# Decoder layer on 8 cores: the next head's queries taken ahead of its keys in projection, rotation and split

### Which function is being tuned?

```python
def attn(x, Wq, Wk, Wv, Wo):                   # 16 heads of 128
    q, k, v = split_heads(x @ Wq), split_heads(x @ Wk), split_heads(x @ Wv)
    q, k = apply_rope(q, cos, sin), apply_rope(k, cos, sin)
    scores = einsum('bhqd,bhkd->bhqk', q, k) / sqrt(128)
    scores = where(causal, NEG_INF, scores)
    return merge_heads(softmax(scores) @ v) @ Wo
x = x + attn(layernorm(x), Wq, Wk, Wv, Wo)
x = x + xattn(layernorm(x), ctx, ...)          # softmax(q k^T) of a 512 x 256 context, applied to x
x = x + ffn(layernorm(x), ...)                 # gelu-gated, 4-bit weights with scales, width 4096
```

### What was edited?

In each pass of the loop the queries of head s+1 come ahead of its keys: on TensorE in the projections, on VectorE in the sine and cosine products, the swap, the sum and the low part, on ScalarE in the high part. No instruction is added, removed or resized. Head 0, ahead of the loop, already had its queries first.

```diff
@@ tensor
                 scores(s)
+                project(s + 1, 0)
                 project(s + 1, 1)
-                project(s + 1, 0)
                 if s in VALUES:
                     values(*VALUES[s])
@@ scalar
                 if s in VALUES:
+                    hi_of_qk(s + 1, 0)
                     hi_of_qk(s + 1, 1)
-                    hi_of_qk(s + 1, 0)
                     copy_values(*VALUES[s])
                     copy_probs(s)
                 else:
                     copy_probs(s)
+                    hi_of_qk(s + 1, 0)
                     hi_of_qk(s + 1, 1)
-                    hi_of_qk(s + 1, 0)
@@ vector
                 if s + 1 < H:
+                    sine_and_cosine(s + 1, 0)
                     sine_and_cosine(s + 1, 1)
-                    sine_and_cosine(s + 1, 0)
+                    swap_pairs(s + 1, 0)
                     swap_pairs(s + 1, 1)
-                    swap_pairs(s + 1, 0)
+                    rotate(s + 1, 0)
                     rotate(s + 1, 1)
-                    rotate(s + 1, 0)
+                    lo_of_qk(s + 1, 0)
                     lo_of_qk(s + 1, 1)
-                    lo_of_qk(s + 1, 0)
```

### What did one profiled run look like?

The page is one execution under the profiler, slowest core; times in us unless marked ns, Lnnn a source line. Parts: engine busy times, 40 slices in busy tenths (PEclk is TensorE's granted clock), DMA queues, the critical chain, the costliest instruction groups (busy, mean ns, idle before and its releaser), DMA issues.

```text
span 430.1 us, 5954 instructions; the slowest of 8 cores (425.1 to 430.1 us)
## 1 busy us (share of the span) xinstructions
PE 372.3 (87%) x2114; PEld 317.8 (74%) x2114; DVE 352.9 (82%) x612; ACT 197.9 (46%) x329; POOL 208.5 (48%) x100
## 2 busy tenths in 40 slices
PE   8599899999999999997798957769876776987697
PEld 4288688888888888886677946768775676877595
DVE  1988597778777797985688699999999999999932
ACT  1456535555546457653352454455533435553230
POOL 0337244444344335451220556776666677766661
PEclk9989899999999999998899988998898899889899
DMA  7963534433611132433200565545445564451001
GB/s 187 257 179 92 153 99 84 113 93 96 203 57 50 57 134 76 145 100 109 62 2 0 109 163 147 146 78 133 118 121 139 149 131 121 105 125 57 1 2 49
DMA packets 15757, 45.60 MB, mean 106 GB/s; under 512 B 1648, under 2 KB 2416, under 8 KB 15728
## 3 DMA queue, kind: packets, MB, share of 16 engines
q1 hardware_dynamic: 15728, 45.23, 39.7%
HBM read 44.70 MB, written 0.52 MB: 105 GB/s over the span
## 4 chain that ended last, share of the span: by engine, by line
PE 44%; DVE 43%; issue 7%; ACT 2%; DMA 2%; SPq 1%; POOL 1%; DVEq 0%; ACTq 0%
PE bank L384 11%; PE bank L385 11%; PE bank L386 11%; DVE bits L925 7%; DVE w_f L949 7%; DVE bits L926 7%; DVE bits L924 6%; PE bank L489 3%; DVE gated L1059 2%; PE bank L443 2%; DMA x_others<-x_in 2%; DVE value L934 2%; DVE value L935 1%; PE bank L464 1%; PE bank L467 1%
## 5 line engine op out<-in xcount | busy, mean ns | idle before, releaser
L346 POOL TENSOR_TENSOR w_lo<-w_f,w_hi 128x1024 fp32r<-128x1024 f32 x48 | 130.4, 2743 | 83.0 <-ACT w_hi L645 83.0
L645 ACT ACTIVATE w_hi<-w_f 128x1024 fp32r<-128x1024 f32 x48 | 50.4, 1054 | 84.8 <-DVE w_f L949 83.9
L346 POOL TENSOR_TENSOR wh_lo<-wqk_raw,wh_hi 128x1024 fp32r<-128x1024 f32 x16 | 39.5, 2471 | 73.5 <-ACT wh_hi L645 73.5
L384 PE MATMUL bank<-xT,w_hi 128*128 128x256 f32 x252 | 70.5, 280 | 0.0
L386 PE MATMUL bank<-xT,w_lo 128*128 128x256 f32 x252 | 70.4, 279 | 0.0
L385 PE MATMUL bank<-xT,w_hi 128*128 128x256 f32 x252 | 70.3, 279 | 0.0
L384 PE MATMUL bank<-w_hi,g_hi 128*128 128x512 f32 x64 | 32.5, 508 | 38.3 <-DVE g_lo L1063 38.3
L949 DVE SCALAR_TENSOR_TENSOR w_f<-value,scales 128x1024 f32<-128x1024 fp8e4 x48 | 58.3, 1263 | 8.4 <-POOL w_lo L346 8.0
L384 PEld LDWEIGHTS bank<-xT,w_hi 128*128 128x128 f32 x252 | 47.5, 189 | 0.7
L385 PEld LDWEIGHTS bank<-xT,w_hi 128*128 128x128 f32 x252 | 47.3, 188 | 0.6
L384 PEld LDWEIGHTS bank<-w_hi,g_hi 128*128 128x128 f32 x64 | 15.1, 237 | 44.0 <-DVE g_lo L1063 41.0
(11 more groups left out here) (119 smaller groups left out, 878.0 us busy)
## 6 DMA issues: line engine op xcount, KB each, us to landing
codes<-codes_in SPq DMA_DIRECT2D x16, 768.0 KB, 7.7
wqk_raw<-wqk_in SPq DMA_DIRECT2D x16, 512.0 KB, 4.0
scales<-scales_in SPq DMA_DIRECT2D x16, 512.0 KB
wv_raw<-wv_in SPq DMA_DIRECT2D x16, 256.0 KB, 6.4
wo_raw<-wo_in SPq DMA_DIRECT2D x16, 256.0 KB, 3.3
scales<-scales_in SPq DMA_DIRECT2D x16, 256.0 KB
cx<-ctx_in SPq DMA_DIRECT2D x2, 256.0 KB, 3.6
x<-x_in SPq DMA_DIRECT2D x2, 256.0 KB, 6.6
```

Source lines behind the costliest of these rows:

```text
L346: pool.tensor_tensor(dst, src, hi.bitcast(F32), ALU.subtract).then_inc(done, 1)
L384: pe.matmul(dst, hi, rhi, start=first, stop=False)
L645: act.activation(dst, src, ACT.Copy).then_inc(done, 1)
```

### What were the times without the change?

| | us |
|---|---|
| median of 3 runs | 433.56 (432.71 to 446.32) |
| profiled execution, its own time | 431.93 |
| its span, slowest core | 430.1 (cores: 425.1 to 430.1) |

### What was expected?

The end of VectorE's rotation was taken to set TensorE's pace. Losses of 7 us in 8 to 9 heads, 2.5 in four late ones and 0.5 in the last two sum to 10 us: 433.56 to about 443.5, range 439.5 to 447.5.

### What happened to the run time?

The kernel now needs 1.8% more time.

The kernel after took 440.96 us (median of 6 runs, 440.27 to 447.44). The ratio to the kernel before is 1.0185, with a 95% interval of 1.0112 to 1.0258, so the change made the kernel slower, by 7 to 8 us; whether by more than 2% stays open. The ratio leaves out the slow runs (443.78, 444.95 and 446.32 us of the six of before, whose plain median is 439.13, and 447.44 us of after), but it holds one run of after at 445.27 us in which two cores had a clock of 0.84, and without that one it would be about 1.016.

The account below looks back on a forecast made before the run.

Parts of the forecast that it names:

- the second cost: Queries' projection waits for the context's low part, its 0.2 us weight load no longer hidden: both projections end about 0.2 us later.
- the longer products: VectorE after the last projection: keys' two products of 0.69 us instead of queries' two of 0.42, 0.6 us per head.
- the context matmuls have no slack: Loop over heads: context matmuls start after idle stretches, 4.7 us in 11; the rotation's end sets TensorE's pace, delays paid in full.
- the head behind the cross-attention's scaling: One head where VectorE comes late and never waited for the keys: it now waits, an estimated 1.5 us.
- the three heads with extra weight work: Three heads where VectorE comes late and never waited for the keys: they now wait, an estimated 0.3 us in each.
- the last two heads: The two heads without values: gain and lose about equally, 0.5 us lost.
- a lower granted clock through longer idle stretches: Longer idle stretches could lower the granted clock, which would add a few microseconds.
- The heads with values: Some 8 to 9 heads lose 7 us together; four where VectorE comes late lose 2.5 us more.
- the plain heads: Some 8 to 9 heads, from those where VectorE waited for the keys and head 0: 0.8 to 0.9 us each, 7 together.
- The strongest way to the other side: Context matmuls, freed earlier from the queries' low part, start earlier: one microsecond regained in several heads, 430 us; held unlikely.

Follow-up runs that it names:

- the first half of the change: Against the kernel before, only projections and sine and cosine products take the queries first, the rest keeps the keys first: 444.10 us, ratio 1.0236.

### Why was the prediction right in its direction and cause, and where its sizes were off?

**The main cause.** The change made the kernel slower, by a ratio of 1.0185 (1.0112 to 1.0258, 440.96 us), because it lengthens the work that VectorE has still to do when TensorE's last projection of a pass has landed. TensorE needs the same 4.4 us for both projections in either order, but with the queries (256 columns) first, the work left over is the sine and cosine products of the 512 keys, 2 x 0.69 us, instead of those of the 256 queries, 2 x 0.42 us. From the first of these products to VectorE's first swap of pairs are 1.22 us after and 0.68 before. Little behind it had slack: rotation, high parts, copies of values and probabilities and then the context matmuls follow on each other. So each head with values takes 12.2 us instead of 11.5. Three runs show it. With only the projections and these products reordered a head took 12.2 us and the kernel 444.10. With only the later steps reordered it took 11.5 and the kernel 430.31. With VectorE and ScalarE reordered but TensorE left as it was, so that all four products came behind the last projection, it took 12.7 us and the kernel 447.06. A fourth run sets the second cost apart, TensorE's wait for the context's low part: with that wait alone added a head took 11.63 us. So of the 0.78 us that heads 3 to 8 lost each on core 2 (from 11.46 to 12.24 in the mean), 0.17 are the wait, 0.55 the longer products (12.18 with the first half of the change, less 11.63) and 0.06 the order of the later steps.

**Point by point.**

- That the context matmuls have no slack and are held by the chain from the rotation: right. Their idle time in one head went from 0.38 to 1.01 us. The Trainium skill, in "PSUM — Partial Sum Buffer", section "Engine vs sequencer instructions", calls the queues of ScalarE, VectorE and GpSimd strict first-in first-out. The trace agrees: VectorE sat idle 1.39 us behind the queries' products, with the keys' next in its list.
- That 0.6 us a head would come from the longer products left at the end: right, 0.55 us.
- That both projections would end 0.2 us later for the wait on the context's low part: right. With that wait alone added, and the keys still first, a head took 0.17 us longer and the kernel 1.0060 (1.0033 to 1.0087) times as long. The wait is there because the queries' product and the context share a PSUM bank. The same page of the Trainium skill, section "PSUM bank collisions raise a hardware error", asks for semaphores by bank and quadrant and not by address; no run here tried to do without.
- That the head behind the cross-attention's scaling would pay 1.5 us, because VectorE comes late there, never waited for the keys before and now would: right in size, 10.68 to 12.2 us, and only partly in reason. With the wait for the context's low part alone added that head already took 11.65 us, so 0.97 of the 1.5 us come from that wait, since VectorE makes this low part late, and about 0.6 from the longer products.
- That the three heads with extra weight work would pay only 0.3 us each: this term was too small. They lost 0.7 to 0.9 us each, as much as the others. In the trace of before VectorE did not wait for the keys in these heads; after, it still waits 0.71 to 0.77 us for them on core 2, about as long as the loss. I took its extra work for long enough to cover nearly all of it.
- That the last two heads, which have no values, would lose about 0.5 us together: wrong in sign. On a core with a steady clock they gained 0.37 and 0.31 us. Their contexts wait for the queries' low part alone, since the probabilities are copied first. With the later steps alone reordered these heads fell from 11.1 to 10.1 us, a gain of 1.0 us each, and the late products take back 0.7.
- That a lower granted clock through longer idle stretches could add a few microseconds: not seen. In the last two heads the clock moved the other way: before it was lower there on five of the eight cores (0.86 to 0.93 over one pass), after it was 1.00 on all. On core 2 the gain of the last two heads was 2.5 us with this, against 0.7 on core 7. In the feed-forward part (240 to 425 us) the clock of the profiled execution was lower than before, on six of the eight cores 0.80 against 0.91 or 0.92, but VectorE is busy almost throughout there, and from the low part of head 14's context to the end these six cores took 214.5 to 217.1 us, against 214.7 to 218.3 for the same cores before.

**The sum.** 10 us were predicted, and 7 to 8 measured (a ratio of 1.016 to 1.0185 on 433.56 us). Averaged over the eight cores of the two profiled executions the span grew by 8.5 us: heads 2 to 12 took 9.2 us more, head 1 took 1.1 more, and the last two heads 1.8 less. The heads with values were forecast at 9.5 us together, heads 0 and 1 among them, against 9.2 + 1.1 measured, so the sum was close there, in part by luck: the term for the three heads with extra weight work was too small and the one for the plain heads a little too large (0.8 to 0.9 us each, measured 0.78). What was missed lies in the last two heads, 1.2 us by their own timing and a further 1.8 us by the clock on a core like 2. The share of head 1 is uncertain, since its pass varies by more than a microsecond from core to core within one kernel. The strongest way to the other side, context matmuls that start earlier once the queries are ready, came true in just the last two heads.

### What carries over to other kernels?

Where one engine makes two products in turn and another works on each as it lands, put the one last whose follow-up work is shorter; the total is the same and only the remainder after the last one counts. The order of production and the order of the later steps are separate choices: take first in the later steps what the next consumer waits for. Here the second choice alone, the queries first only from the swap on, gave a ratio of 0.9905 (0.9872 to 0.9938), and the first alone, the queries first only in projections and products, cost 1.0236. Before moving a product ahead, look which wait it brings to the front: one that had been hidden behind its neighbour now holds both (0.17 us in a plain head here, 0.97 in the head where the awaited low part is late).

### What did the runs show of the hardware?

In the last two heads the granted clock went with the length of one stop. Ahead of the context matmuls of these heads TensorE's weight loads stood idle, equally long on every core. The table has, for one profiled execution of each kernel, that stop and the clock over the passes of heads 13 and 14:

| kernel | stop, us | head 13 | head 14 |
|---|---|---|---|
| only projections and products reordered | 3.2 | 0.87 to 0.95 on all eight cores | 0.88 to 0.91 on all eight |
| VectorE and ScalarE reordered, TensorE not | 2.8 | 0.86 on four, 1.00 on four | 0.90 to 0.97 on seven, 1.00 on one |
| before | 2.7 | 0.86 to 0.92 on five, 1.00 on three (3, 5, 7) | 0.92 to 0.93 on the same five, 1.00 on three |
| before, the keys' projection made to wait for the context's low part | 2.7 | 0.86 to 0.96 on seven, 1.00 on one | 0.90 to 0.93 on the same seven, 1.00 on one |
| after | 2.2 | 1.00 on all eight | 1.00 on all eight |
| only the later steps reordered | 1.7 to 1.8 | 1.00 on all eight | 1.00 on all eight |

So in these runs the stop of 2.2 us never went with a lower clock, those of 2.7 and 2.8 did on some cores, and that of 3.2 on all. The length alone does not decide it: the same stop of 2.7 us met five cores in one kernel and seven in the other, and 2.8 us only four in head 13. Two kernels' rows of heads 13 and 14 on core 2, before and then after (window, its length, busy us and counts of PE, PEld, DVE, ACT and POOL, granted clock, DMA share, GB/s; these windows are a little wider than a pass):

```profile
188.00:201.00 13.00, 10.70 (x57) 9.19 (x56) 8.32 (x24) 5.40 (x12) 3.66 (x2) 0.89 0.29 95
201.00:213.00 12.00, 9.71 (x52) 8.31 (x51) 7.64 (x22) 4.33 (x11) 1.30 (x1) 0.93 0.36 96
```

```profile
198.00:210.00 12.00, 10.23 (x60) 8.54 (x59) 7.97 (x23) 5.46 (x12) 3.65 (x2) 1.00 0.18 62
210.00:222.00 12.00, 10.23 (x56) 8.33 (x56) 8.55 (x25) 5.07 (x13) 1.85 (x2) 1.00 0.34 129
```

At the lower clock the eight weight loads of the context took longer. In the timeline of core 2, before and then after, the loads of head 13:

```profile
197.79 2.31 PEld L489 LDWEIGHTS bank<-pT,v 128*128 128x128 f32 x8 [2.70 <-issue]
```

```profile
208.05 1.38 PEld L489 LDWEIGHTS bank<-pT,v 128*128 128x128 f32 x8 [2.18 <-issue]
```

They span 2.31 us against 1.38 us for the same eight loads. The Trainium skill, in "TensorE: Matmul & The Clock Gate", section "What's actually happening", says that the clock has two states, 1.2 and 2.4 GHz, set by how busy the array has been. The rows agree in kind: single loads of this line lasted 0.19 us at the granted clock of 1.00 and up to 0.34 us in the kernel before; a mean of 0.89 is a mix of both levels.

A low clock need not cost time. In the feed-forward part, from 260 to 400 us, core 0 had a granted clock of 0.93 before and 0.76 after, while VectorE was busy for 139.6 of the 140 us in both, and from the low part of head 14's context to its end core 0 took 216.8 us before and 214.5 after. Rows of core 0, before and then after:

```profile
260.00:400.00 140.00, 108.29 (x693) 98.03 (x692) 139.62 (x112) 60.98 (x67) 93.98 (x35) 0.93 0.42 119
```

```profile
260.00:400.00 140.00, 118.85 (x668) 108.01 (x669) 139.59 (x115) 62.56 (x67) 90.67 (x33) 0.76 0.44 125
```
